# A fused decoder kernel on eight cores: another order of work at the end of the first attention stage

### What is the reference?

```python
x = x + _L0_attn_ref(_layernorm(x), Wq, Wk, Wv, Wo)      # causal, 16 heads in 4 groups, rotary; the change is at its end
x = x + _L0_xattn_ref(_layernorm(x), L0_xattn_k, fside_S2_0, ctx, ctx, 8)   # a convolution stage, next in the kernel
x = x + _L0_ffn_ref(_layernorm(x), ...)                   # 16 experts
x = x + _L1_attn_ref(_layernorm(x), W_q, W_kv, W_o)       # its weights are folded ahead ("folds"); W_q, W_kv are centred
x = x + _L1_xattn_ref(ctx, ctx, _layernorm(x), L1_xattn_ssm_kernel, L1_xattn_D, 8)   # its taps get D on the diagonal ("skips")
x = x + _L1_ffn_ref(_layernorm(x), ...)
```

### What does the change do?

Row sums and centring leave VectorE: ScalarE takes each row sum with a copy that accumulates, scaled by -1/D, and centres with that as a bias, the second matrix and both centrings behind all other work of the stage. The last unit's queries and keys are turned before an output product (that of unit M - 4) and its scores run inside this product. Its values are weighed into bank 1 in place of the shared bank. Its row maxima are taken in two halves with the reciprocal of the unit before between them, and the output product of unit M - 3 moves between the two folds and the last units. The last group's output weights are split in halves at units M - 3 and M - 2, the group before it one unit earlier; the first expert weights' split moves forward on ScalarE and wholly into this stage on GpSimd. Two of eight skips move behind the last row maxima, the others one unit later, and some pair products move in GpSimd's list.

```diff
@@ -412,16 +412,15 @@
         self.core = core
         self.raw = core.sbuf(ctx, "fold_raw", [P, 3, DC, D])
         self.waves = core.sbuf(ctx, "waves", [P, 2, P])
-        self.row_sum = core.sbuf(ctx, "row_sum", [P, 2, DC])
-        self.row_mean = core.sbuf(ctx, "row_mean", [P, 2, DC])
+        self.minus_mean = core.sbuf(ctx, "minus_mean", [P, 2, DC])
         self.w = core.sbuf(ctx, "fold_w", [P, DC, 3 * D])
         self.taps = core.sbuf(ctx, "taps1_sb", [P, CH, D])
         self.before = core.sbuf(ctx, "before_sb", [P, P])
         self.dcol = core.sbuf(ctx, "dcol", [P, CH])
 
         self.y = core.sbuf(ctx, "ahead_y", [P, CB, S, CW])
-        (self.raw_loaded, self.taps_loaded, self.centred, self.skip_added, self.pairs_made, self.done, self.kept) = core.sems(
-            "ahead_", "raw_loaded taps_loaded centred skip_added pairs_made done kept")
+        (self.raw_loaded, self.taps_loaded, self.means_done, self.centred, self.skip_added, self.pairs_made, self.done,
+         self.kept) = core.sems("ahead_", "raw_loaded taps_loaded means_done centred skip_added pairs_made done kept")
 
     def load_taps(self, sp):
         dram = self.core.dram
@@ -438,17 +437,19 @@
             sp.dma_start(self.waves[:, i, :], dram[name]).then_inc(self.raw_loaded, 16)
         sp.dma_start(self.before[:, :], dram["before"]).then_inc(self.raw_loaded, 16)
 
-    def row_means(self, dve):
-
-        dve.wait_ge(self.raw_loaded, 16 * self.RAW_LOADS)
-        self.core.settle(dve, dve.tensor_reduce(self.row_sum[:, :, :], self.raw[:, 0:2, :, :], AX.X, ALU.add))
-        self.core.settle(dve, dve.tensor_scalar(self.row_mean[:, :, :], self.row_sum[:, :, :], 1.0 / D, None, ALU.mult))
-    def centre(self, dve):
-
-        for i in range(2):
-            for c in range(DC):
-                row = self.raw[:, i, c, :]
-                dve.tensor_scalar(row, row, self.row_mean[:, i, c:c + 1], None, ALU.subtract).then_inc(self.centred, 1)
+    def row_means(self, act, i):
+
+        act.wait_ge(self.raw_loaded, 16 * self.RAW_LOADS)
+        for c in range(DC):
+            act.activation(self.w[:, c, i * D:(i + 1) * D], self.raw[:, i, c, :], ACT.Copy, scale=-1.0 / D,
+                           accum_out=self.minus_mean[:, i, c:c + 1]).then_inc(self.means_done, 1)
+
+    def centre(self, act, i):
+
+        act.wait_ge(self.means_done, (i + 1) * DC)
+        for c in range(DC):
+            row = self.raw[:, i, c, :]
+            act.activation(row, row, ACT.Identity, bias=self.minus_mean[:, i, c:c + 1]).then_inc(self.centred, 1)
 
     def add_skip(self, dve, heads):
 
@@ -559,6 +560,14 @@
     ps_t, ps_pT, ps_oT, ps_y = bank[2], bank[5], bank[6], bank[7]
     ps_y_last = ps_t[:, 0:D]
 
+    def ps_o(m):
+        return bank[1] if m == M - 1 else ps_oT
+
+    WO_PARTS = KV + 1
+
+    def wo_parts(g):
+        return g + 1 if g < KV - 1 else WO_PARTS
+
     ps_q, ps_kv = ([bank[0], ps_pT] + [bank[0]] * (M - 2)), ([bank[1], ps_oT] + [bank[1]] * (M - 2))
     ps_s = bank[3:5]
 
@@ -668,26 +677,30 @@
             pe.wait_ge(pt_lo, m + 1)
             pe.wait_ge(v_hi, m + 1)
             pe.wait_ge(v_lo, m + 1)
-            wait_from(pe, ot_lo, m)
-            three_pass(pe, ps_oT[:, :], (v_h[:, m % VR, :], v_l[:, m % VR, :]), (pT_h[turn(m)][:, :], pT_l[turn(m)][:, :]),
+            if m == M - 1:
+                pe.wait_ge(rope_mul, M)
+            else:
+                wait_from(pe, ot_lo, m)
+            three_pass(pe, ps_o(m)[:, :], (v_h[:, m % VR, :], v_l[:, m % VR, :]), (pT_h[turn(m)][:, :], pT_l[turn(m)][:, :]),
                        True, True).then_inc(pv_done, 1)
 
-        def project_out(m):
+        def project_out(m, heads=range(REP)):
             g, b = divmod(m, B)
-            pe.wait_ge(wo_hi, g + 1)
-            pe.wait_ge(wo_lo, g + 1)
+            pe.wait_ge(wo_hi, wo_parts(g))
+            pe.wait_ge(wo_lo, wo_parts(g))
             pe.wait_ge(ot_hi, m + 1)
             pe.wait_ge(ot_lo, m + 1)
 
 
             alone = m == M - 1
             out = ps_y_last if alone else ps_y[:, b * D:(b + 1) * D]
-            for h in range(REP):
+            for h in heads:
                 of_head = slice(h * S, (h + 1) * S)
                 last = three_pass(pe, out, (oT_h[turn(m)][:, of_head], oT_l[turn(m)][:, of_head]),
                                   (wo_h[:, g % 2, h, :], wo_l[:, g % 2, h, :]), (m == 0 or alone) and h == 0,
                                   m >= M - 2 and h == REP - 1, skip_group_check=True)
-            last.then_inc(wo_done, 1)
+            if REP - 1 in heads:
+                last.then_inc(wo_done, 1)
 
         pe.wait_ge(core.blank_set, 1)
         core.warm_clock(pe, ps_t, WARM_BEFORE_X)
@@ -708,21 +721,22 @@
             else:
                 if m + 2 < M:
                     project(m + 2)
-                if m == M - 2:
-                    project_out(m - 2)
                 turn_qk(m + 1)
+            if m == M - 2:
+                project_out(m - 2, range(0, REP - 1))
+                scores(m + 1)
+                project_out(m - 2, range(REP - 1, REP))
             if m >= 1:
                 weigh_values(m - 1)
-            if m == M - 2:
-                scores(m + 1)
             if 2 <= m < M - 2:
                 project_out(m - 2)
 
         turn_probs(M - 2)
-        fill()
+        fill(0)
+        project_out(M - 3)
         turn_probs(M - 1)
         weigh_values(M - 2)
-        project_out(M - 3)
+        fill(1)
         weigh_values(M - 1)
         project_out(M - 2)
         project_out(M - 1)
@@ -754,6 +768,12 @@
             act.wait_ge(wo_loaded, 16 * (g + 1))
             wait_from(act, wo_done, B * (g - 1))
             copy_hi(act, wo_h[:, g % 2, :, :], wo_raw[:, :, :]).then_inc(wo_hi, 1)
+
+        def split_last_out(k):
+            g, heads = KV - 1, slice(2 * k, 2 * k + 2)
+            act.wait_ge(wo_loaded, 16 * KV)
+            act.wait_ge(wo_done, B * (g - 1))
+            copy_hi(act, wo_h[:, g % 2, heads, :], wo_raw[:, heads, :]).then_inc(wo_hi, 1)
 
         def copy_qk(m):
             act.wait_ge(tq_done, m + 1)
@@ -782,7 +802,7 @@
         def output_hi(m):
             act.wait_ge(pv_done, m + 1)
             wait_from(act, wo_done, turn_free(m))
-            copy_hi(act, oT_h[turn(m)][:, :], ps_oT[:, :]).then_inc(ot_hi, 1)
+            copy_hi(act, oT_h[turn(m)][:, :], ps_o(m)[:, :]).then_inc(ot_hi, 1)
 
         split_first_q(0)
         for b in range(B):
@@ -801,7 +821,10 @@
             exps(m)
             if m < M - 2:
                 copy_qk(m + 1)
-            values_hi(m + 1)
+                values_hi(m + 1)
+            if m == M - 3:
+                values_hi(m + 2)
+                ring.split_out_hi(act, 0)
             if 1 <= m < M - 2:
                 output_hi(m - 1)
             if m == 0:
@@ -811,16 +834,22 @@
                 split_kv(m // 2 + 2)
             if m == 1:
                 split_out(1)
+            if m == 3:
+                split_out(2)
             if m == 4:
-                split_out(2)
+                ring.split_in_hi(act, 0)
+            if m >= M - 3:
+                split_last_out(m - (M - 3))
         exps(M - 1)
         probs_hi(M - 2)
-        split_out(3)
+        ahead.row_means(act, 0)
         probs_hi(M - 1)
         output_hi(M - 2)
-        ring.split_hi(act, 0)
+        fill()
         output_hi(M - 1)
-        fill()
+        ahead.centre(act, 0)
+        ahead.row_means(act, 1)
+        ahead.centre(act, 1)
 
     def gpsimd(pool):
         def add_rotated(m):
@@ -845,8 +874,13 @@
             pool.wait_ge(wo_hi, g + 1)
             sub_lo(pool, wo_l[:, g % 2, :, :], wo_raw[:, :, :], wo_h[:, g % 2, :, :]).then_inc(wo_lo, 1)
 
+        def split_last_out(k):
+            g, heads = KV - 1, slice(2 * k, 2 * k + 2)
+            pool.wait_ge(wo_hi, KV + k)
+            sub_lo(pool, wo_l[:, g % 2, heads, :], wo_raw[:, heads, :], wo_h[:, g % 2, heads, :]).then_inc(wo_lo, 1)
+
         EARLY_PAIRS = 2
-        PAIRS_AT = {3: (2, 3), 5: (4, 5, 6), 7: (7,)}
+        PAIRS_BEFORE, PAIRS_AT = {3: (2,), 4: (3,), 5: (6,)}, {4: (4, 5), 7: (7,)}
         pool.memset(core.minus_half[:, :], -0.5).then_inc(core.half_set, 1)
         pool.wait_ge(core.half_set, 1)
         core.norm_gpsimd(pool, 0)
@@ -857,18 +891,23 @@
         ahead.pairs(pool, range(0, EARLY_PAIRS))
         for m in range(M):
             normalise(m)
+            ahead.pairs(pool, PAIRS_BEFORE.get(m, ()))
             if m + 2 < M:
                 add_rotated(m + 2)
-            if m + 1 < M:
                 values_lo(m + 1)
+            if m == M - 3:
+                values_lo(m + 2)
             if m in (0, 2):
                 split_kv(m // 2 + 2)
             if m == 1:
                 split_out(1)
-            if m in (4, 7):
-                split_out(m // 2)
+            if m == 3:
+                split_out(2)
+            if M - 3 <= m < M - 1:
+                split_last_out(m - (M - 3))
```

(31 more changed lines are left out.)

### What did one profiled run look like?

One profiled execution on the slowest core, in us unless ns is written; L12 is line 12 of the kernel. 1 busy time (PEld: TensorE's weight loads), 2 busy tenths in 40 slices (PEclk: granted clock), 3 DMA queues, 4 the chain that ended last, 5 costly groups with the idle time before them and its releaser, 6 DMA issues.

```text
span 225.8 us, 4457 instructions; the slowest of 8 cores (225.2 to 225.8 us)
## 1 busy us (share of the span) xinstructions
PE 203.8 (90%) x1488; PEld 186.2 (82%) x1488; DVE 167.5 (74%) x416; ACT 123.6 (55%) x299; POOL 145.0 (64%) x158
## 2 busy tenths in 40 slices
PE   8795989999657899898999999998987999999994
PEld 6485779998457698797899999997666989999993
DVE  2677987989699599674999999884275866576833
ACT  2445968573762550446667775676463158556530
POOL 3219996787484789593888788756046474675630
PEclk9999999999999999999999999999999999888888
DMA  5973699808850630044444665466003003440001
GB/s 128 294 252 86 205 271 306 292 0 212 257 186 0 183 132 3 0 131 151 128 154 142 188 204 167 142 197 217 10 0 118 24 0 139 144 139 3 0 0 46
DMA packets 12261, 29.64 MB, mean 131 GB/s; under 512 B 2256, under 2 KB 5200, under 8 KB 11984
## 3 DMA queue, kind: packets, MB, share of 16 engines
q1 hardware_dynamic: 12240, 29.37, 42.1%
HBM read 29.10 MB, written 0.26 MB: 130 GB/s over the span
## 4 chain that ended last, share of the span: by engine, by line
PE 64%; DVE 18%; issue 5%; ACT 4%; POOL 4%; DMA 3%; SPq 1%; DVEq 0%; ACTq 0%; POOLq 0%
PE bank L122 15%; PE bank L123 14%; PE bank L124 14%; DMA a_w_raw<-in_L_attn_in 3%; DVE c_oT L1092 3%; PE bank L634 2%; ACT a_pr L773 2%; PE bank L1729 2%; PE bank L632 2%; PE bank L631 2%; PE bank L1573 2%; DVE fold_raw L451 1%; PE bank L1275 1%; PE bank L655 1%; PE bank L648 1%
## 5 line engine op out<-in xcount | busy, mean ns | idle before, releaser
L138 POOL TENSOR_TENSOR f_h_l<-f_h,f_h_h 128x256 fp32r<-128x256 f32 x39 | 31.6, 811 | 27.6 <-ACT f_h_h L134 27.6
L122 PE MATMUL bank<-f_xT_h,in_h 128*128 128x256 f32 (+1 forms) x164 | 47.4, 289 | 0.0
L123 PE MATMUL bank<-f_xT_l,in_h 128*128 128x256 f32 (+1 forms) x164 | 47.2, 288 | 0.0
L124 PE MATMUL bank<-f_xT_h,in_l 128*128 128x256 f32 (+1 forms) x164 | 47.2, 288 | 0.0
L138 POOL TENSOR_TENSOR in_l<-in_raw,in_h 128x512 fp32r<-128x512 f32 x26 | 35.2, 1353 | 2.9 <-DVE xn L224 1.6
L122 PEld LDWEIGHTS bank<-f_xT_h,in_h 128*128 128x128 f32 (+1 forms) x164 | 32.3, 197 | 0.0
L123 PEld LDWEIGHTS bank<-f_xT_l,in_h 128*128 128x128 f32 (+1 forms) x164 | 32.2, 196 | 0.0
L124 PEld LDWEIGHTS bank<-f_xT_h,in_l 128*128 128x128 f32 (+1 forms) x164 | 32.1, 196 | 0.0
L134 ACT ACTIVATE in_h<-in_raw 128x1024 fp32r<-128x1024 f32 x21 | 22.2, 1057 | 15.7 <-PE bank L124 15.7
L122 PE MATMUL bank<-out_h,f_h_h 128*128 128x256 f32 (+1 forms) x82 | 25.9, 316 | 1.1 <-ACT f_h_h L134 0.9
L124 PE MATMUL bank<-out_h,f_h_l 128*128 128x256 f32 (+1 forms) x82 | 23.7, 289 | 0.0
(11 more groups left out here) (216 smaller groups left out, 594.8 us busy)
## 6 DMA issues: line engine op xcount, KB each, us to landing
in_raw<-in_L_in SPq DMA_DIRECT2D x21, 512.0 KB, 3.5
out_raw<-in_L_out SPq DMA_DIRECT2D x21, 256.0 KB, 3.9
taps_sb<-in_taps SPq DMA_DIRECT2D x2, 2048.0 KB, 12.1
a_w_raw<-in_L_attn_in SPq DMA_DIRECT2D x3, 768.0 KB, 6.4
a_wo_raw<-in_L_attn_out SPq DMA_DIRECT2D x4, 512.0 KB, 6.1
a_w_raw<-in_L_attn_in SPq DMA_DIRECT2D x3, 256.0 KB, 5.2
picked<-in_pick SPq DMA_DIRECT2D x1, 704.0 KB, 13.4
x<-in_x SPq DMA_DIRECT2D x1, 256.0 KB, 2.8
```

The lines of the kernel that those rows point to most:

```text
L122: pe.matmul(out, lh, rh, start=start, stop=False, **more)
L123: pe.matmul(out, lh, rl, start=False, stop=False, **more)
L124: return pe.matmul(out, ll, rh, start=False, stop=stop, **more)
L138: return eng.tensor_tensor(dst, src, hi.bitcast(F32), ALU.subtract)
```

### What were the times without the change?

| | |
|---|---|
| device time, median of 3 runs | 227.77 us (227.74 to 228.08) |
| the profiled execution, its own time | 227.83 us |
| span of the profiled core | 225.8 us (all cores 225.2 to 225.8) |
| busy, share of the span | PE 90%, PEld 82%, DVE 74%, ACT 55%, POOL 64% |
| 62 to 68 us: PE, DVE, ACT, POOL busy | 3.48, 5.68, 3.82, 4.85 us of 6.00 |
| 76 to 90 us: PE, DVE, ACT, POOL busy | 13.94, 11.68, 5.12, 12.91 us of 14.00 |
| granted TensorE clock, 50 to 96 us | 1.00 |
| granted TensorE clock, 195 us to the end | 0.81 |

### What was predicted before the run?

VectorE's list, not TensorE, was taken to bound the first attention's end (about 62 to 71 us). 6.0 + 0.7 - 1.3 = 5.4 us, with some 0.3 more and a few tenths against, gave 5.3 less: 222.4 us, range 221.2 to 224.6.

### Faster or slower?

New time over old: 0.9827, so faster.

The changed kernel takes 223.96 us and the kernel before, measured beside it, 228.07 us; the ratio is 0.9827, with a 95% interval of 0.9812 to 0.9841. That is 1.7% faster, well beyond the interval, by some 3.9 to 4.1 us, inside the range, and 1.2 to 1.4 us short of the 5.3 us that were forecast.

The account below looks back on a forecast made before the run.

Parts of the forecast that it names:

- the durations of the chain taken as time saved: End of the first attention: row sums, means and centring leave VectorE's chain of waits, 1.14 + 1.74 + 3.12 = 6.0 us.
- let 1.3 us come back: Last two units: with VectorE free, the path through normalising, turning, both splits and products gives back about 1.3 us.
- The term that was too small: Last attention unit: rotated queries ready at 55.35 us but turned only at 56.07, so starting sooner gains 0.7 us.
- The two late skips: VectorE, end of first attention: 1.2 us at 0.6 each, where it would otherwise wait for the last probabilities' turning.
- The output weights' split moved to unit 3: Unit 3: the split waits for its weights to land; named within the strongest way to a slower kernel.
- the way to a slower kernel that was feared: Unit 3's split and GpSimd's 2.39 us remainder delay several units, ScalarE's centring the convolution: about 228.5 us; slower 0.03.
- The 0.3 us expected from GpSimd's earlier split of expert weights: Ahead of the convolution's pairs: GpSimd's 1.27 us split goes, but only some 0.3 us of it was waited for.
- the fall stay with the work: Later stages: the granted clock's fall near 190 us was to shift along with the work.

### Why was the prediction right in direction and range, and too high in size?

**What was gained, and by what.** The main cause is that the last attention unit's own chain of steps runs without waiting: its last output product starts 4.56 us sooner (71.02 to 66.46 us), 1.6 us because the unit is turned sooner and 2.95 us because three waits behind it are all but gone (1.06 us for VectorE at the row means, 0.74 us for the PSUM bank that the values of all units shared, 1.31 us for VectorE at the centring; 0.16 us are left). Taking one part at a time out of the changed kernel lengthened the way from the scores of unit M - 2 to the last output product, on cores at the full clock, by 1.76 us with the sums and centring back on VectorE, 1.25 us with the last unit turned behind an output product again, 0.74 us with the shared bank and 0.36 us with the skips in their old places: 4.1 us of the some 4.6 us by which the change shortened it (18.16 to 18.28 before, 13.62 to 13.66 after). The rest of the change and how the parts act together weren't tried apart.

**The step that failed: the durations of the chain taken as time saved.** The prediction took 1.14 us of sums, 1.74 of means and 3.12 of centring, 6.0 us of VectorE's list in the chain of waits, as removed, and let 1.3 us come back. With just these moved to ScalarE in the kernel before, the last output product came 2.2 to 2.3 us sooner on the cores whose clock stayed up, where 6.0 - 1.3 = 4.7 us were expected, and the kernel took 226.41 us. A chain followed backwards goes through whichever engine came last; beneath those 6.0 us the last unit was being normalised, turned, split and weighed on GpSimd, TensorE and ScalarE, which takes its time whether VectorE is busy or not. What counted was how long VectorE was late for it: 1.06 and 1.31 us. Besides, 2.0 of the centring's 3.12 us were no work of VectorE: with GpSimd idle beside it the same four operations took 1.13 us. So 3.6 to 3.8 of the 6.0 us come back, not 1.3.

**The term that was too small.** The earlier start was put at 0.7 us, from queries that were ready at 55.35 us and turned at 56.07. The queries themselves also came 0.89 us sooner, at 54.46, and the last unit was turned 1.55 us sooner. About half of the queries' gain, counted from the scores of unit M - 2, is one of three skips that had left the place ahead of them on VectorE: with three skips there again the queries came 0.42 us later. The other half goes with the time that three skips take in that place, 1.60 us in that run and 2.05 us in the kernel before, where GpSimd split 128x1024 output weights beside them; that this is the cause was not tried. The bank's 0.74 us the sum named nowhere. With these sizes it would be 2.4 for the two waits on VectorE, 1.6 for the start and 0.7 for the bank, less the 0.16 us that are left: 4.56 us at the last output product. That the forecast came as near as it did is in part luck, as the terms that were too small made up for much of the one that was too large.

**Two ideas that held.** The two late skips lie in a wait of VectorE: it still idles 0.70 us behind them. The output weights' split moved to unit 3 follows the work ahead of it without idling, on ScalarE at 41.37 us and on GpSimd at 43.17; it puts GpSimd's next normalisation off by 0.44 us (45.08 to 45.52), and the units up to the last still keep their 6.10 us pace, so the way to a slower kernel that was feared did not open. The 0.3 us expected from GpSimd's earlier split of expert weights did not show: the distance from the normalised x to the convolution's first product is 2.66 us in both kernels, and both the stage's end and the convolution's end moved by 4.57 us.

**From the stage to the whole.** Of 4.57 us at the end of the convolution, 4.34 us are left when the second attention adds to x (171.17 to 166.83 us) and 4.12 at the last addition (222.27 to 218.15 us). Part of the second step is the late fall of TensorE's clock. Windows of the kernel before, then of the changed one, around it:

```profile
191.00:192.00 1.00, 1.00 (x10) 1.00 0.00 0
...
192.00:193.00 1.00, 1.00 (x10) 0.87 0.10 25
```

```profile
185.00:186.00 1.00, 1.00 (x10) 1.00 0.53 201
...
186.00:187.00 1.00, 1.00 (x10) 0.85 0.00 0
```

The clock leaves 1.00 in the microsecond from 192 us before and from 186 us after, 6 us sooner, while the work is only 4.35 us ahead there. So some 1.7 us more of work is done at 0.81; an estimate from these rows is 1.7 x (1 / 0.81 - 1) = 0.4 us, of which 0.2 us is seen. The prediction had the fall stay with the work. The 0.23 us lost ahead of the second attention go at the end of the first expert stage, between 150.7 us (still 4.62 us ahead) and 157.6 us (4.34) of the kernel before; why is not explained.

### What carries over to other kernels?

Before the durations on a chain of waits are summed, look in each of them for the moment at which the step behind it could have started: only the time from there to its real start can be won. When the last unit of a pipeline is alone, its own latency sets the end, so give it its own buffers, start it ahead of work that can wait, and keep long preparations for later stages out of the lists of all engines it passes. Compare such kernels on all cores at the same granted clock: a reordering that opens a gap in TensorE's work can cost as much again through the clock (here 1.25 us for the order, 1.3 to 1.5 us for the clock).

### What did the runs show of the hardware?

**VectorE's instructions took longer beside GpSimd's.** The same four centrings (128x256 each, SBUF to SBUF) took 1.13 us with GpSimd idle and 3.12 us beside its splits. The kernel before shows both by itself: on its core 2, whose clock had fallen, ScalarE and with it GpSimd came later to the split (68.34 us), and the centring, which ended at 68.51, took 1.13 us. VectorE, then GpSimd, of that core:

```profile
67.38 1.13 DVE L451 TENSOR_SCALAR fold_raw<-fold_raw,row_mean 128x256 f32<-128x256 f32 x4
...
68.34 1.31 POOL L138 TENSOR_TENSOR in_l<-in_raw,in_h 128x512 fp32r<-128x512 f32 x1 [1.80 <-ACT out_h L134]
```

The scaling of 4 row sums a partition ended, in the kernel before and with the sums back on VectorE, within 0.04 us of the GpSimd instruction beside it. The first product of the convolution stage, before beside a GpSimd split of 1.27 us and the pair products behind it, after with GpSimd idle, in the timelines of the two kernels:

```profile
75.38 1.80 DVE L1082 SCALAR_TENSOR_TENSOR c_w<-xn,skip,ctok 128x512 f32<-128x512 f32 x1
...
70.81 0.75 DVE L1121 SCALAR_TENSOR_TENSOR c_w<-xn,skip,ctok 128x512 f32<-128x512 f32 x1
```

1.80 us against 0.75 for the same operation. So 2.0 of the 3.12 us that looked like centring come with GpSimd's work beside it, and no wait is shown for them: they stand inside the duration. The Trainium skill (SBUF — State Buffer, Who interferes with whom) says that the two share one pair of ports, and that where a VectorE instruction needs it too, whoever issues first has it for its whole instruction while the other is blocked. The scaling that ended with GpSimd's instruction agrees with that; that the ports are the cause was not tried apart.

**TensorE's clock fell behind gaps of 1.6 to 2.1 us, on some cores and not on others.** In the changed kernel the longest gap at the end of the stage, ahead of turning the probabilities of unit M - 2, is 1.22 to 1.25 us, and the clock stayed at 1.00 there on all eight cores, as it did with the shared bank back and with the skips back, where that gap is no longer. Behind the 1.57 us gap in the same place of the kernel before it fell to 0.50 on two of eight cores, and on five of eight with the sums on ScalarE alone; behind 1.96 us, with the last unit turned late again, on six; behind 2.07 to 2.10 us ahead of the last values, with the sums back on VectorE, on five. In the kernel before, the products had slack: from the scores of unit M - 2 to the last output product those two cores took 18.18 and 17.50 us, no longer than the others' 18.16 to 18.28, and the shorter one is the core above whose centring took 1.13 us. The change made that slack small: with the last unit turned late again, the cores whose clock fell were 1.3 to 1.5 us longer than the others.
